# Linear attention: the complement branch through a constant matrix, and softmax inverses moved out of q and k

### What is the reference?

```python
q = jax.nn.softmax(to_heads(q), axis=-1)
k = jax.nn.softmax(to_heads(k), axis=-1)
v = to_heads(v)
comp_q = 1.0 - q
comp_k = 1.0 - k
idx = np.pi / 2 * jnp.arange(1, m + 1, dtype=jnp.float32) / m
sin = jnp.sin(idx)[None, None, :, None]
cos = jnp.cos(idx)[None, None, :, None]

def feat(x):
    return jnp.concatenate([x * sin, x * cos], axis=-1)
qf, comp_qf = (feat(q), feat(comp_q))
kf, comp_kf = (feat(k), feat(comp_k))

def branch(qf_, kf_):
    kv = jnp.einsum('bhld,bhlm->bhdm', kf_, v)
    z = 1.0 / jnp.maximum(jnp.einsum('bhld,bhd->bhl', qf_, kf_.sum(axis=2)), EPS)
    return jnp.einsum('bhld,bhdm,bhl->bhlm', qf_, kv, z)
attn = branch(qf, kf) + branch(comp_qf, comp_kf)
out = attn.transpose(2, 0, 1, 3).reshape(tgt_len, bsz, embed_dim)
out = out @ Wo + bo
```

### Which lines change?

The second branch is no longer computed from complements. A constant 256 x 256 matrix `near`, 14 times the cosine of the difference of the angles, is loaded once, and TensorE multiplies it with v (`far`, four matmuls a round); its row sums `near_sum` go into the second denominator. q and k stay exponentials: the inverse sum of k goes into the factor by which v is scaled (`totals` writes it beside v, where it also gives the denominators), and the inverse sum of q goes into the division. The sums and the final product keep one branch, q has one transposed copy, the division is one pass over both chunks with five chained links, and the addition is one instruction instead of two. v and the exponentials have two buffers, and the turned q has a PSUM bank of its own.

```diff
         z = ph.sb("z", [P, H, 2, D])
-        e = ph.sb("exp", [P, H, 2, D])
         red = ph.sb("red", [P, H * 2 * HEADS])
-        red2 = ph.sb("red2", [P, H * 2 * HEADS])
-        qk = ph.sb("qk", [P, 2, H, 2, D])
-        ck = ph.sb("ck", [P, 2, H, D])
-        v_sb = ph.sb("v", [P, H, D])
+        over_sum = ph.sb("over_sum", [P, 2, H, 2, HEADS])
+        qk = ph.sb("exp", [P, 2, H, 2, D])
+        v_sb = ph.sb("v", [P, 2, H, D])
+        near = ph.sb("near", [P, H, S])
+        near_sum = ph.sb("near_sum", [P, H])
         vs = ph.sb("v_trig", [P, 2, H, 2, HEADS, DV])
-        q_t = ph.sb("q_t", [P, 2, C, S])
-        qs = ph.sb("q_trig", [P, 2, 2, C, S])
-        kvd = ph.sb("kv", [P, C, 2, 2, HALF, DV])
-        den = ph.sb("den", [P, 2, HEADS])
-        prod = ph.sb("prod", [P, H, 2, HEADS, DH])
+        q_t = ph.sb("q_t", [P, C, S])
+        qs = ph.sb("q_trig", [P, 2, C, S])
+        kvd = ph.sb("kv", [P, C, 2, HALF, DV])
+        den = ph.sb("den", [P, 2, H, HEADS])
+        both = ph.sb("both", [P, H, HEADS])
+        prod = ph.sb("prod", [P, 2, H, HEADS, DH])
...
                 sp.dma_start(trig_rows[:, :, :], tables["trig"].partition_broadcast(P)).then_inc(s_w, 16)
                 sp.dma_start(trig_cols[:, :, :], tables["trig_cols"]).then_inc(s_ones, 16)
...
                 def scale_q(t, p):
                     pool.wait_ge(s_qt, t + 1)
 
-                    wait(pool, s_n, H * t)
-                    for branch in range(2):
-                        for trig in range(2):
-                            last = nc.gpsimd.tensor_tensor(qs[:, branch, trig, :, :], q_t[:, branch, :, :],
-                                                           trig_rows[:, trig, :].unsqueeze(1).to_broadcast([P, C, S]), ALU.mult)
+                    wait(pool, s_n, t)
+                    for trig in range(2):
+                        last = nc.gpsimd.tensor_tensor(qs[:, trig, :, :], q_t[:, :, :],
+                                                       trig_rows[:, trig, :].unsqueeze(1).to_broadcast([P, C, S]), ALU.mult)
                     last.then_inc(s_qs, 1)
 
                 def scale_v(t, p):
                     pool.wait_ge(s_v, t + 1)
-
-                    wait(pool, s_kv_ps, KV * (t - 1))
+                    pool.wait_ge(s_far_from, t + 1)
                     for h in range(H):
                         for trig in range(2):
                             last = nc.gpsimd.tensor_tensor(
-                                vs[:, p, h, trig, :, 0:DH], v_sb[:, h, :].rearrange("p (n d) -> p n d", n=HEADS),
-                                trig_cols[:, h, trig:trig + 1].unsqueeze(2).to_broadcast([P, HEADS, DH]), ALU.mult)
+                                vs[:, p, h, trig, :, 0:DH], v_sb[:, p, h, :].rearrange("p (n d) -> p n d", n=HEADS),
+                                vs[:, p, h, trig, :, DH].unsqueeze(2).to_broadcast([P, HEADS, DH]), ALU.mult)
                     last.then_inc(s_vs, 1)
 
-                def add(t, p, h):
-                    pool.wait_ge(s_prod, H * t + h + 1)
-                    if h == 0:
-                        wait(pool, s_ot_ps, t)
-                    nc.gpsimd.tensor_tensor(o[:, h, :], prod[:, h, 0, :, :].rearrange("p n d -> p (n d)"),
-                                            prod[:, h, 1, :, :].rearrange("p n d -> p (n d)"), ALU.add).then_inc(s_o, 1)
+                def add(t, p):
+                    pool.wait_ge(s_prod, t + 1)
+                    pool.wait_ge(s_far, t + 1)
+                    wait(pool, s_ot_ps, t)
+                    nc.gpsimd.tensor_tensor(o[:, :, :].rearrange("p h d -> p (h d)"),
+                                            prod[:, 0, :, :, :].rearrange("p h n d -> p (h n d)"),
+                                            prod[:, 1, :, :, :].rearrange("p h n d -> p (h n d)"), ALU.add).then_inc(s_o, 1)
...
                 def turn_o(t, p):
-                    pe.wait_ge(s_o, H * t + H)
-
-                    pe.wait_ge(s_qt, min(t + 2, B) if isinstance(t, int) else t + 2)
+                    pe.wait_ge(s_o, t + 1)
+                    wait(pe, s_y, t)
...
                 def turn_q(t, p):
-                    pe.wait_ge(s_qk, t + 1)
-
-                    wait(pe, s_y, t - 1)
+                    pe.wait_ge(s_exp, t + 1)
+
+                    wait(pe, s_qt, t)
                     for c in range(C):
                         for h in range(H):
-                            last = nc.tensor.transpose(ps_b[:, c * S + h * P:c * S + (h + 1) * P],
+                            last = nc.tensor.transpose(ps_q[:, c * S + h * P:c * S + (h + 1) * P],
                                                        qk[:, p, h, 0, c * P:(c + 1) * P], k.identity[:, :])
                     last.then_inc(s_qt_ps, 1)
 
                 def sums(t, p):
-                    pe.wait_ge(s_ck, t + 1)
                     pe.wait_ge(s_vs, t + 1)
 
-                    wait(pe, s_prod, H * t)
+                    wait(pe, s_prod, t)
                     for m in range(C):
-                        for branch in range(2):
-                            j = m * 2 + branch
-                            if j >= 2:
-                                pe.wait_ge(s_kv, KV * t + j - 1)
-                            for h in range(H):
-                                keys = qk[:, p, h, 1, m * P:(m + 1) * P] if branch == 0 else ck[:, p, h, m * P:(m + 1) * P]
-                                last = nc.tensor.matmul(
-                                    ps_n[1][:, branch, 0:2 * WIDE], keys, vs[:, p, h, :, m * HALF:(m + 1) * HALF, :],
-                                    start=(h == 0), stop=(h == H - 1))
-                            last.then_inc(s_kv_ps, 1)
+                        for h in range(H):
+                            last = nc.tensor.matmul(ps_n[:, m, 0:2 * WIDE], qk[:, p, h, 1, m * P:(m + 1) * P],
+                                                    vs[:, p, h, :, m * HALF:(m + 1) * HALF, :],
+                                                    start=(h == 0), stop=(h == H - 1))
+                        last.then_inc(s_kv_ps, 1)
+
+                def far(t, p):
+                    pe.wait_ge(s_v, t + 1)
+                    wait(pe, s_far, t)
+                    for h in range(H):
+                        for c in range(H):
+                            last = nc.tensor.matmul(ps_r[:, h * D:(h + 1) * D], near[:, c, h * P:(h + 1) * P],
+                                                    v_sb[:, p, c, :], start=(c == 0), stop=(c == H - 1))
+                    last.then_inc(s_r, 1)
 
                 def apply(t, p):
                     pe.wait_ge(s_qs, t + 1)
-                    pe.wait_ge(s_kv, KV * t + KV)
+                    pe.wait_ge(s_kv, C * t + C)
                     for h in range(H):
-                        wait(pe, s_prod, H * (t - 1) + h + 1)
-                        for branch in range(2):
-                            for m in range(C):
-                                for trig in range(2):
-                                    last = nc.tensor.matmul(
-                                        ps_n[h][:, branch, m * WIDE:(m + 1) * WIDE], qs[:, branch, trig, m, h * P:(h + 1) * P],
-                                        kvd[:, m, branch, trig, :, :].rearrange("p n d -> p (n d)"),
-                                        start=(trig == 0), stop=(trig == 1))
-                        last.then_inc(s_n, 1)
-
-                pipeline(pe, B, [(M, turn_q), (F, project), (O, turn_o), (M, sums), (O, project_o), (0, turn_x), (M, apply)])
+                        for m in range(C):
+                            for trig in range(2):
+                                last = nc.tensor.matmul(
+                                    ps_n[:, h, m * WIDE:(m + 1) * WIDE], qs[:, trig, m, h * P:(h + 1) * P],
+                                    kvd[:, m, trig, :, :].rearrange("p n d -> p (n d)"),
+                                    start=(trig == 0), stop=(trig == 1))
+                    last.then_inc(s_n, 1)
+
+                pipeline(pe, B, [(M, turn_q), (F, project), (O, turn_o), (M, sums), (O, project_o), (M, far), (0, turn_x), (M, apply)])
...
                 def copy_q(t, p):
                     act.wait_ge(s_qt_ps, t + 1)
                     wait(act, s_qs, t)
-                    nc.scalar.copy(q_t[:, 0, :, :].rearrange("p c n -> p (c n)"), ps_b[:, :])
-                    nc.scalar.activation(q_t[:, 1, :, :].rearrange("p c n -> p (c n)"), ps_b[:, :], ACT.Copy,
-                                         bias=1.0, scale=-1.0).then_inc(s_qt, 1)
+                    nc.scalar.copy(q_t[:, :, :].rearrange("p c n -> p (c n)"), ps_q[:, :]).then_inc(s_qt, 1)
 
                 def exponent(t, p):
                     act.wait_ge(s_shift, t + 1)
 
-                    wait(act, s_qk, t)
-                    nc.scalar.activation(e[:, :, :, :].rearrange("p h i d -> p (h i d)"),
+                    wait(act, s_kv_ps, C * (t - 1))
+                    wait(act, s_qt_ps, t - 1)
```

(161 more changed lines are left out.)

### What does the profiler show before the change?

The page is one execution under the profiler, slowest core; times in us unless marked ns, Lnnn a source line. Parts: engine busy times, 40 slices in busy tenths (PEclk is TensorE's granted clock), DMA queues, the critical chain, the costliest instruction groups (busy, mean ns, idle before and its releaser), DMA issues. The chain is left out here.

```text
span 3777.8 us, 68431 instructions
## 1 busy us (share of the span) xinstructions
PE 2924.8 (77%) x19242; PEld 2305.7 (61%) x19257; DVE 2763.9 (73%) x6297; ACT 1777.6 (47%) x3739; POOL 1541.8 (41%) x1786
## 2 busy tenths in 40 slices
PE   0022554999999824999799789999799999948887
PEld 0021222677776813888799778888666666636665
DVE  2737775888887194444488778888599999959997
ACT  4641664666665203444333222222155555548887
POOL 0512664565553202333366557666422222212232
PEclk9999666999999556999899989999899999979999
DMA  3301112112220203333212200000100001000000
GB/s 134 92 6 45 45 47 62 38 37 33 32 37 14 93 1 105 98 98 100 78 56 59 66 9 17 17 17 17 41 23 22 22 23 26 12 23 21 22 22 26
DMA packets 141130, 164.02 MB, mean 43 GB/s; under 512 B 41456, under 2 KB 124016, under 8 KB 140784
## 3 DMA queue, kind: packets, MB, share of 16 engines
q1 hardware_dynamic: 119920, 105.23, 9.0%
q0 software_dynamic: 21120, 57.70, 6.3%
HBM read 113.60 MB, written 49.28 MB: 43 GB/s over the span
## 5 line engine op out<-in xcount | busy, mean ns | idle before, releaser
L1475 ACT ACTIVATE xattn_probs<-xattn_shifted 128x308 f32<-128x308 f32 x512 | 235.6, 460 | 332.7 <-DVE xattn_shifted L1538 331.9
L1381 PE MATMUL xattn_ps_s<-xattn_k_diag,xattn_q_t 128*128 128x308 f32 x1024 | 350.0, 424 | 1.0 <-POOL xattn_k_diag L1300 1.0
L1388 PE MATMUL xattn_ps_p<-identity,xattn_probs 128*77 128x128 f32 x2048 | 311.9, 275 | 21.0 <-ACT xattn_probs L1475 20.7
L1481 ACT COPY xattn_p_t<-xattn_ps_p 77x512 f32<-77x512 f32 x512 | 290.4, 567 | 20.0 <-PE xattn_ps_p L1388 19.6
L1388 PEld LDWEIGHTS xattn_ps_p<-identity,xattn_probs 128*77 128x77 f32 x2048 | 243.6, 148 | 60.0 <-ACT xattn_probs L1475 42.7
L1300 POOL TENSOR_TENSOR xattn_k_diag<-xattn_k_t,same_head 128x616 f32<-128x616 f32 x128 | 160.7, 1279 | 153.0 <-ACT xattn_k_t L1459 152.3
L1847 PE MATMUL chosen_ps_h<-chosen_w,chosen_x_t 128*128 x816 | 209.8, 405 | 2.9 <-DVE chosen_x_t L1929 1.8
L2041 PE MATMUL shared_ps<-shared_x_t,shared_w 128*128 128x256 f32 x1536 | 197.2, 285 | 1.4 <-DVE shared_x_t L2111 1.4
L2041 PEld LDWEIGHTS shared_ps<-shared_x_t,shared_w 128*128 128x128 f32 x1536 | 191.2, 194 | 1.8 <-DVE shared_x_t L2111 1.8
L2264 POOL TENSOR_TENSOR linear_q_trig<-linear_q_t,linear_trig_rows 128x512 f32<-128x512 f32 x128 | 189.1, 1512 | 3.5 <-ACT linear_q_t L2402 3.5
L1847 PEld LDWEIGHTS chosen_ps_h<-chosen_w,chosen_x_t 128*128 128x128 f32 x816 | 148.8, 189 | 46.6 <-issue 12.5
(11 more groups left out here) (423 smaller groups left out, 8492.2 us busy)
## 6 DMA issues: line engine op xcount, KB each, us to landing
chosen_rows<-chosen_o SPq DMA_DIRECT2D x68, 256.0 KB, 2.2
ternary_experts_raw<-in_L_attn_gp_w SPq DMA_DIRECT2D x8, 1024.0 KB, 4.9
x_resident<-in_x SPq DMA_DIRECT2D x32, 256.0 KB, 2.7
x_rows<-gates_x_in SPq DMA_DIRECT2D x32, 256.0 KB, 2.1
attention_rows<-linear_out SPq DMA_DIRECT2D x32, 256.0 KB, 2.1
xattn_rows<-attention_rows SPq DMA_DIRECT2D x32, 256.0 KB, 2.7
out<-conv_x_out SPq DMA_DIRECT2D x32, 256.0 KB, 2.1
expert_rows<-experts_o SPq DMA_DIRECT2D x24, 256.0 KB, 2.1
```

Source lines behind the costliest of these rows:

```text
L1381: nc.tensor.matmul(ps_s[g % 2][:, 0:GROUP * SC], q_t[:, p, c, h * P:(h + 1) * P], k_diag[:, p, c, first:first + GROUP, :], start=True, sto ...
L1388: last = nc.tensor.transpose(ps_p[g % 2][0:SC, j * P:(j + 1) * P], probs[:, g % 2, j, :], k.identity[:, :])
L1475: nc.scalar.activation(probs[:, g % 2, :, :], shifted[:, g % 2, :, :], ACT.Exp).then_inc(s_p, 1)
L1481: nc.scalar.copy(p_t[0:SC, gg % 2, :, h * P:(h + 1) * P], ps_p[g % 2][0:SC, :].rearrange("p (n q) -> p n q", n=GROUP)).then_inc(s_pt, 1)
```

### How fast was the old version?

| | us |
|---|---|
| median of 3 runs (3779.14 to 3781.4) | 3780.09 |
| the profiled execution's own time | 3779.76 |
| its span in the profile | 3777.8 |
| mean granted TensorE clock, share of full speed | 0.926 |
| first extraction of sums (L2475) of the linear phase starts at | 2199.4 |
| last one starts at | 2698.9 |

### Faster or slower?

New time over old: 0.9767, so faster.

The changed kernel takes 3693.28 us (median of 4 runs, 3689.79 to 3694.46) against 3780.74 us before; the ratio is 0.9767, with a 95% interval of 0.975 to 0.9784. The profiled execution's span is 3690.5 us instead of 3777.8 us. VectorE starts the last output addition of the phase at 2623.1 us instead of 2711.4 us, so the whole difference lies in this phase.

A forecast was written before the change was run, and what follows sets the result against it. TensorE was taken to set the 16.1 us round: less 5.2, plus 1.8 gives 12.7 us, plus 0.5 for handovers 13.2 us. Over 32 rounds 93 us, less 2 for the load: 3780 - 91 = 3689 us, range 3668 to 3722.

The forecast's parts named there:

- TensorE's work would come to 12.7 us a round: Linear-attention phase: TensorE, which sets the 16.1 us round, loses 5.2 us and gains 1.8 us for the constant-matrix product.
- the 1.35 us wait between the halves of the sums: TensorE's pause in the sums while VectorE takes a bank away; claimed to go, since each head half has its own bank.
- VectorE would come from 13.6 to 12.0 us a round: VectorE loses 1.25 us and two 0.43 us extractions, gains 0.5 us; 12.6 us with gaps, almost balanced with TensorE.
- 0.3 us more had been allowed: VectorE's division, now five chained links, was claimed to gain about 0.3 us a round.
- The removed multiplication of 1.25 us: VectorE's multiplication by the inverse sums, counted as 1.25 us a round taken from VectorE.
- 0.5 us a round would be lost to handovers: Division (3.3 us), then GpSimd's addition (1.5 us), must end before TensorE turns o, 4.75 us after the final product ends.
- GpSimd, with two of its four scalings of q gone, stays off the path: GpSimd loses two of four 1.5 us scalings of q and was claimed not to affect the round.
- The forecast of 3689 us: Predicted time of the whole changed kernel, from 3780 us less 91 us; 8 times in 10 between 3668 and 3722 us.
- the 93 us predicted: Saving over the phase's 32 rounds, each going from 16.1 to 13.2 us, before the matrix load is taken off.
- the load of the new matrix: Loading the constant matrix was claimed to cost 2 us, taken off the saving.
- The strongest way to a slower kernel: Small chained VectorE instructions beside GpSimd and the late addition serialise the round at 16.3 us: 3788 us; slower 0.02.

### Why was the prediction right?

The main cause of the 87 us is TensorE. It issued almost without a break before and does so after, and the change took both work and a wait from it. With the wait alone taken away from the old kernel (the second half of the sums in banks of their own) it took 3734.2 us, 45.8 us less, with TensorE never idle and a round of 14.62 us against 16.14 us. With the new kernel's product with the constant matrix issued ahead of the turn of o, so that TensorE is again never idle, the round was 12.79 us. So a round gave up 1.83 us of TensorE work (14.62 - 12.79) and a wait of 1.52 us, and took on a new wait of 0.34 us: 3.01 us, which is the measured step from 16.14 to 13.13 us. Relieving VectorE and GpSimd in the old kernel (the multiplication by the inverse sums cut to one group of 16 and two of four scalings of q left out), with TensorE's work kept, gave only 25.4 us, and that by shortening the same wait, from 1.27 to 0.55 us a round.

Point by point:

- That TensorE's work would come to 12.7 us a round, by halving the sums and the final product and adding four matmuls of the size of the output projection, held: 12.79 us. The new product takes 1.89 us, exactly like the projection it was priced by. Two small errors cancel in this sum: TensorE's own work fell by 1.83 us and not by the 2.05 us forecast, and the wait that went was 1.52 us and not 1.35 us.
- That the 1.35 us wait between the halves of the sums would go with the shared banks held. By distances between starts it was worth 1.52 us.
- That VectorE would come from 13.6 to 12.0 us a round and so be nearly balanced with TensorE held in its conclusion. With the new product left out the round fell only to 12.16 us, with VectorE 97% busy. The sum itself was 0.5 us off: counted as the 13.6 us were, by the sum of its groups, VectorE took 12.5 us after. The small instructions of the division rose from 1.07 to 1.96 us a round, where 0.3 us more had been allowed, and the shift, left at 1.95 us, fell to 1.76 us.
- The removed multiplication of 1.25 us, the largest term of VectorE's relief, turned out to be worth almost nothing by itself: put back into the new kernel it gave 3695.0 us, within the spread of the 3693.3 us without it. The shift fell to 1.31 us at the same time, and VectorE's idle time took the rest.
- That 0.5 us a round would be lost to handovers, the addition on GpSimd arriving late for the turn of o, held: 0.34 us, and 9.9 us of the total when it was removed. The wait was foreseen, its size was not worked out: 3.3 us of division and 1.5 us of addition against 4.75 us gives 0.05 us, and the 0.5 us was an allowance.
- The step that failed is that GpSimd, with two of its four scalings of q gone, stays off the path. Its scalings of q ran beside VectorE's shift in the old kernel and stretched it. With two of the four left out of the old kernel and nothing else changed, the shift went from 1.95 to 1.30 us and the kernel took 3761.9 us, 19.4 us less, since VectorE came sooner to the extractions on which TensorE waited (0.62 us a round instead of 1.27 us). In the new kernel GpSimd is still not off the path: TensorE's 0.52 us wait for the addition comes only in the rounds in which GpSimd scales v beside two small additions of the division, which then take 0.82 us instead of 0.36 us. That is read from the timeline; no run took it apart. The forecast time didn't suffer, because the separate banks removed that wait whatever its cause; a change that had relieved GpSimd alone would have been forecast at nothing.
- The forecast of 3689 us was 4 us low. The steady rounds gave 32 x 3.01 = 96 us, more than the 93 us predicted, and the phase as a whole 88.3 us (its last output at 2711.4 us before, 2623.1 us after). About 8 us of the steady gain don't reach the total. Part of it is the load of the new matrix, for which the prediction took off 2 us: the first maximum of the phase starts at 2184.4 us instead of 2182.9 us, 1.5 us later, behind GpSimd's first copy, which waits for the transfer of the row sums. The rest lies in the first and last rounds, in which the engines don't overlap fully and which shrink less; the prediction had no term for them. That the total came within 4 us is partly luck: this missing term and the allowance for the handovers, 0.16 us a round too large, pull in opposite directions.

On the way in which GpSimd and VectorE meet, the Trainium skill (GPSIMD Engine Reference, 1. Specifications) says that GpSimd's SBUF interfaces are shared with VectorE, with contention for VectorE instructions that have two SBUF inputs or run in a two-port mode. The traces agree: the shift, which reads two SBUF tensors, took 1.22 to 2.23 us depending on what GpSimd did, while adding the bias to q and k, of the same size but reading one of its inputs from PSUM, took 1.22 us in both kernels, in the old one beside the same scalings. They also show the other side paying: where the shift took 1.30 us in the new kernel, GpSimd's two scalings of q beside it took 3.49 us instead of 2.51 us.

The strongest way to a slower kernel, more than 3 us of waiting from many small chained instructions, didn't appear: TensorE's idle time after is 5.4 us in 263 us.

### What carries over to other kernels?

When one engine issues almost without a break, price a change by what it takes from that engine, its waits included, and check with an experiment that removes the wait alone: here banks that were already there gave half of the gain for an edit of a few lines. Before calling an engine off the path, look at whether the instructions beside it on another engine take longer than others of their shape: in the old kernel the shift took 1.95 us and the multiplication by the inverse sums, of the same size, 1.25 us. When two engines are within a microsecond of each other, try the order in which work is issued too: here issuing one product earlier was worth 10 us, while 1.22 us a round more or less on VectorE was worth 2 us.

### What did the runs show of the hardware?

- Where an instruction of GpSimd and one of VectorE run at the same time, either can become longer. The shift (128x1024 with two SBUF inputs) took 1.95 us in the kernel before and 1.22 us with both engines relieved. In the changed kernel it alternated from round to round; the minimum, median and maximum in ns are in this line of the view by source line:

```profile
L2461 DVE TENSOR_TENSOR linear_z<-linear_z,linear_red x20: 1299/1758/2229, 2302.5 to 2551.9; 128x1024 f32<-128x1024 f32 x20
```

- Small instructions are hit too. The additions of the row sums read and write only 16 values a partition, in SBUF, and took 222 ns at best and 683 ns at worst. The timeline has two of them in 0.36 us with GpSimd idle and two in 0.82 us with GpSimd scaling v beside them:

```profile
L2505 DVE TENSOR_SCALAR linear_den<-linear_both,linear_near_sum x40: 222/228/683, 2310.0 to 2559.7; 128x16 f32<-128x16 f32 x40
```

- The penalty isn't always on VectorE. The multiplication by the inverse sums kept its 1.22 to 1.25 us while GpSimd scaled v beside it, and it was GpSimd's scaling that rose, from 642 to 841 ns. With that multiplication in the new kernel the shift was down to 1.31 us in every round and GpSimd's scalings of q were up, from 1515 to 1763 ns on average. So 1.22 us more VectorE work a round made the kernel only 1.7 us longer in all: the two engines met elsewhere, GpSimd paid and had time for it, and VectorE's own 1.3 us of idle time took the rest.
